# Two position biases sent earlier, three bias rows sent later, and more filler products: an eight-core decoder kernel

## Chip, cores and metric

The kernel runs on all 8 NeuronCores of one Trainium2 chip. Each core computes one element of the batch (128 tokens of width 512) with a full copy of the weights in HBM, and no core sends anything to another. The metric is the device time in microseconds of the slowest core.

## The reference, cut to what matters

Six sublayers, each added to the residual `x`, each fed by a layer norm:

```python
x = x + self_attention(_layernorm(x), int4-coded q, k, v, o weights)      # 32 heads of 128
x = x + cross_attention(_layernorm(x), context, position_bias, mask, ...)  # 32 heads, rmsnorm inside
x = x + experts(_layernorm(x), gate_w, lora_A, lora_B)                     # 8 experts, top 2, rank 64
x = x + narrow_attention(_layernorm(x), Wq, Wk, Wv, Wo)                    # 32 heads of 16
x = x + cross_attention_1(_layernorm(x), context, Wq, bq, Wkv, bkv, Wo, bo)
x = x + ffn(_layernorm(x), weight, bias, adapters chosen by lora_start_indices)
```

In the second line the scores are `q @ k.T + position_bias[head]`, masked, then a softmax. `bkv` is in the program as `bias_k` and `bias_v`, `bo` as `bias_o`, the bias of the last line as `bias_ffn`, and `lora_start_indices` as `starts`.

## The kernel before

**Weights.** All weights are cut into 77 blocks of 1 MB (128 partitions x 2048 values of 4 bytes). Their order is written down in `block_order` and counted by `NUMBER`. The SyncE (SP) queue sends each block as two halves of 512 KB into one of 5 raw slots (`WeightStream.load`, L231), after waiting until the block five places earlier is done with its slot. For self-attention blocks (integer codes) that is when TensorE has used them. For all others it is when ScalarE has rounded them to the high part (`high`, L244) and VectorE and GpSimd have computed the low part (`low`, L260 and L252). TensorE makes three products for each tile: high by high and high by low (L147), low by high (L152); self-attention uses one fp32 product instead (L163).

**Everything else that is loaded** goes through the same SP queue at places written into its program. The calls `load(n)` send all blocks below `n` first. Position bias (256 KB for the 4 heads of one step) goes into one of three slots of `head_mask`, which VectorE adds to the scores (L1281). The scales of self-attention use slots 0 and 1 of the same buffer early on, and rows of scales pass through slot 2, `bias_o` and `bias_ffn` until the last code block is dequantized (L1163).

**Order.** In self-attention (steps 0 to 9) step s uses the blocks q of step s and o of step s - 2. The last ones are q7, o5, then k0 of cross-attention, o6, v0, o7. In the first cross-attention step s uses q, k and v of a step ahead, and o of s - 2. After its last block come moe a, k1 of the second cross-attention, moe b, q of the narrow layer, v0 of the second cross-attention, o of the narrow layer, and then the second cross-attention's own steps.

**Who reads what was loaded.** `choose_adapter` on VectorE reads `starts_i` after step 3 of the first cross-attention; `values_back(0)` (VectorE, L1388) reads `bias_v` in step 3 of the narrow layer; GpSimd adds `bias_o` and `bias_ffn` to `x` at the last two norms. `bias_v` lies in the buffer `small_raw`, so its transfer waits for `small_ready` (VectorE, L1362).

**Norms.** At each of the last four norms (moe, narrow, second cross-attention, ffn) TensorE runs `stay_busy(4)`, four products of 512 columns whose result nobody reads (L621). Then it waits for the centered input from VectorE (L1183), turns it (L631), and runs one or two more such products before it waits for ScalarE's copy. ScalarE works in order: `high` of a block waits for that block's transfer even if a copy that TensorE needs is behind it.

Of the kernel before, what the change touches and what calls it, by code (L numbers as in the profile page):

```python
# [25 lines left out]
KT = D // 128  # L26
# [17 lines left out]
SELFATT, CROSS0, NARROW, CROSS1 = 0, 1, 2, 3  # L44
NORM_OF = {SELFATT: 0, CROSS0: 1, "moe": 2, NARROW: 3, CROSS1: 4, "ffn": 5}
# [41 lines left out]
NUMBER = {block: n for n, block in enumerate(ORDER)}  # L87
CODE_NUMBER = {}
# [22 lines left out]
def pool_tiles(n):  # L111

    if n in CODE_NUMBER:
        return 0
    return 1 if ORDER[n][0] == CROSS0 else 2
# [65 lines left out]
class WeightStream:  # L181
# [32 lines left out]
    def load(self, sp, end):  # L214

        for n in self._take("load", end):
            layer, kind, i = ORDER[n]
            for half in range(2):
                a, z = KT // 2 * half, KT // 2 * (half + 1)
                old = n - RAW_SLOTS  # L220
                if old in CODE_NUMBER:
                    sp.wait_ge(self.used, old + 1)
                elif old >= 0:
                    if pool_tiles(old) > a:
                        sp.wait_ge(self.pool_low, POOL_LOW_BEFORE[old] + min(pool_tiles(old), z))
                    if pool_tiles(old) < z:
                        sp.wait_ge(self.dve_low, self.vector_done(old, half))
                to = self.raw_tiles(n, a, z)
                if n in CODE_NUMBER:
                    to = to.bitcast(I32)  # L230
                sp.dma_start(to, self.dram[layer, kind][i, :, a * TILE:z * TILE]).then_inc(self.loaded[n % RAW_SLOTS][half], 16)  # L231
# [53 lines left out]
def decoder(nc, a, out):  # L285
    with ExitStack() as ctx:
        def sb(name, shape, dt=F32):
            return ctx.enter_context(nc.sbuf_tensor(name, shape, dt))

        def sem(name):  # L290
            return ctx.enter_context(nc.semaphore(name))

        stream = WeightStream(nc, ctx, a["blocks"])
# [48 lines left out]
        bias_v = small_raw[:].rearrange("p k c -> p (k c)")[:, 0:NKV * HD]  # L342
        bias_o, bias_ffn = sb("bias_o", [128, D]), sb("bias_ffn", [128, D])
# [10 lines left out]
        starts_i, starts_f = sb("starts_i", [128, n_starts], I32), sb("starts_f", [128, n_starts])  # L354
# [70 lines left out]

        x_loaded, ident_loaded, context_loaded = sem("x_loaded"), sem("ident_loaded"), sem("context_loaded")
        scales_loaded = [sem(f"scales_loaded{i}") for i in range(2)]
        rope_loaded, tables_loaded, rows_loaded = sem("rope_loaded"), sem("tables_loaded"), sem("rows_loaded")
        small_loaded, causal_loaded, bias_v_loaded = sem("small_loaded"), sem("causal_loaded"), sem("bias_v_loaded")
        head_bias_loaded = [sem(f"head_bias_loaded{i}") for i in range(3)]  # L430
        stats_step, centered_ready, norm_turned = sem("norm_step"), sem("centered_ready"), sem("norm_turned")
# [5 lines left out]
        scales_high, scales_ready, choice_ready = sem("scales_high"), sem("scales_ready"), sem("choice_ready")  # L437
# [3 lines left out]
        small_high, small_ready = sem("small_high"), sem("small_ready")  # L441
# [90 lines left out]
        for task in [t for t in tasks if t[0] == SELFATT and t[1] in "kq"] + [(NARROW, "q", 0)]:  # L532
# [4 lines left out]

        tables = [(ln_weight, "ln_weight"), (mask_bytes, "mask"), (cos1, "cos1"), (sin1, "sin1"), (kv_rows, "kv_rows"),
                  (bias_q, "bias_q"), (bias_k, "bias_k"), (up_w, "ffn_up"), (batch_number, "batch_number")]
        rows = [(bias_o, "bias_o"), (bias_ffn, "bias_ffn"), (starts_i, "starts")]  # L540

        @block.sync
        def _(sp):
            def load(end):
                for n in range(stream.next["load"], end):
                    for i, r in enumerate(SPREAD_BY_DMA):
                        if CODE_BLOCKS[r // KT] == n:
                            if i >= len(spread_rows):
                                sp.wait_ge(stream.dequantized, SPREAD_BY_DMA[i - len(spread_rows)] + 1)
                            row = a["scales0"][r // SCALE_ROWS, r % SCALE_ROWS]  # L550
                            sp.dma_start(spread_rows[i % len(spread_rows)], row.partition_broadcast(128))\
                              .then_inc(spread_loaded[i % len(spread_rows)], 16)
                    stream.load(sp, n + 1)

            sp.dma_start(ident[:], a["ident"]).then_inc(ident_loaded, 16)
            load(2)
            for to, name in ((cos0, "cos0"), (sin0, "sin0")):
                sp.dma_start(to[:], a[name]).then_inc(rope_loaded, 16)
            load(RAW_SLOTS)
            sp.dma_start(causal_raw[:], a["causal"]).then_inc(causal_loaded, 16)  # L560
            load(RAW_SLOTS + 2)
            sp.dma_start(scales_raw[:, 1, :], a["scales0"][1]).then_inc(scales_loaded[1], 16)
            load(RAW_SLOTS + 3)
            for to, name in tables:
                sp.dma_start(to[:], a[name]).then_inc(tables_loaded, 16)
            load(2 * RAW_SLOTS + 1)
            sp.dma_start(masked_scores[:], a["contextT"]).then_inc(context_loaded, 16)
            sp.dma_start(small_raw[:], a["small"]).then_inc(small_loaded, 16)
            for s in range(STEPS):
                load(NUMBER[CROSS0, "v", s])  # L570
                if s == 1:
                    sp.wait_ge(stream.dequantized, KT * len(CODE_NUMBER))
                    for to, name in rows:
                        sp.dma_start(to[:], a[name].partition_broadcast(128)).then_inc(rows_loaded, 16)
                if s >= 3:
                    sp.wait_ge(biased, s - 3 + 1)
                if s == 2:
                    sp.wait_ge(stream.dequantized, KT * len(CODE_NUMBER))
                sp.dma_start(head_mask[:, s % 3], a["position_bias"][s]).then_inc(head_bias_loaded[s % 3], 16)
                if s == 5:  # L580
                    sp.wait_ge(small_ready, 1)
                    sp.dma_start(bias_v, a["bias_v"].partition_broadcast(128)).then_inc(bias_v_loaded, 16)
            load(BLOCKS)
            for half in range(2):
                cols = slice(half * D // 2, (half + 1) * D // 2)
                sp.wait_ge(out_ready, half + 1)
                sp.dma_start(out[:, cols], x[:, cols]).then_inc(y_stored, 16)
            sp.wait_ge(y_stored, 32)
# [3 lines left out]
        def _(pe):  # L592
# [25 lines left out]
            def stay_busy(products, bank=proj0):  # L618

                for _ in range(products):  # L620
                    pe.matmul(bank, identR[:], causal4[:].rearrange("p h k -> p (h k)"), start=True, stop=True)  # L621

            def norm(number):

                waits = number > NORM_OF[CROSS0]
                if waits:
                    stay_busy(4)
                for kt in range(KT):
                    if kt % 2 == 0:
                        pe.wait_ge(centered_ready, 2 * number + kt // 2 + 1)  # L630
                    last = pe.transpose(norm_banks[kt // 2][:, kt % 2 * 128:(kt % 2 + 1) * 128],  # L631
                                        centered[:, kt * 128:(kt + 1) * 128], ident[:])
                    if kt % 2:
                        last.then_inc(norm_turned, 1)
                if waits:
                    stay_busy(2 if number == NORM_OF["moe"] else 1)
# [153 lines left out]
            def turn_k(task):  # L790

                layer, _, i = task
                if layer == SELFATT:
                    pe.wait_ge(rotated, ROTATIONS[task])
                else:
                    wait_read(pe, task)
                    if layer == CROSS1 and i > 0:
                        pe.wait_ge(k_ready, K_TURNS[task] - 1)
                turn(turn0 if layer == SELFATT else turn1, k_tok, k_turned)
# [340 lines left out]
        def _(dve):  # L1140
            steps_done = {stats_step: 0, gate_step: 0, adapter_step: 0}

            def chain(instruction, on):

                steps_done[on] += 1
                instruction.then_inc(on, 1)
                dve.wait_ge(on, steps_done[on])
# [225 lines left out]

            def choose_adapter():

                dve.wait_ge(rows_loaded, 16 * len(rows))
                chain(dve.tensor_copy(starts_f[:], starts_i[:]), adapter_step)
                chain(dve.tensor_tensor(begun[:], batch_number[:].broadcast_to([128, n_starts]), starts_f[:], ALU.is_ge),
                      adapter_step)
                chain(dve.tensor_reduce(begun_count[:], begun[:], AX.X, ALU.add), adapter_step)  # L1380
                chain(dve.tensor_tensor(adapter_on[:], begun_count[:].broadcast_to([128, ADAPTERS]), adapter_number[:],
                                        ALU.is_equal), adapter_step)
# [342 lines left out]
```

## Time and profile before

| | us |
|---|---|
| median of 3 runs, slowest core | 406.99 (406.28 to 410.52) |
| the profiled execution, whole | 410.28 |
| its span on core 7, the slowest | 408.7 |
| spans of cores 0 to 7 | 404.1, 406.3, 406.4, 403.4, 404.2, 405.9, 407.0, 408.7 |
| TensorE busy, of core 7's span | 374.9 (92%) |
| VectorE / ScalarE / GpSimd busy | 292.7 / 240.2 / 146.5 |
| bytes moved by DMA | 89.44 MB, mean 219 GB/s |

The profiled execution took 1.6 us beyond its span, and was 3.3 us over the median of the runs. Times in the rows below count from the start of the span of the core that is shown, core 7 unless another is named. A matmul's row gives the time from its start to its modelled end, so neighbours overlap.

### The profile page before, as it was taken

What the parts mean: (1) busy time and instruction counts of PE and PEld (TensorE: products, weight loads), DVE (VectorE), ACT (ScalarE), POOL (GpSimd) and SP (SyncE); (2) the same over time, 40 slices, a digit from 0 to 9 for tenths busy, and PEclk for the clock granted to TensorE, in tenths of its full rate; (3) what the DMA queues carried; (4) which work ended last, traced back from release to release, by engine and by line L of the source; (5) the groups of instructions that cost most, each with busy time, mean ns of one, the idle gap of its engine ahead of it and who ended that gap; (6) DMA issues with size and microseconds to landing.
All of it is one profiled execution on the core that took longest, in us unless ns stands there. A gap on an engine that the chain in (4) does not pass through costs nothing.

```text
span 408.7 us, 6469 instructions; the slowest of 8 cores (403.4 to 408.7 us)
## 1 busy us (share of the span) xinstructions
PE 374.9 (92%) x1713; PEld 269.5 (66%) x1713; DVE 292.7 (72%) x432; ACT 240.2 (59%) x542; POOL 146.5 (36%) x111
## 2 busy tenths in 40 slices
PE   1999998999999789889999989898899899999986
PEld 0554554555566567668878878686578577777764
DVE  0779567775575898779999969755794568887741
ACT  4013333444674678777878879466673468888530
POOL 0012111110323534344425467553800377656301
PEclk9999999999999899999999999989999999999998
DMA  6999899697889999999999999753375069980000
GB/s 198 290 285 255 189 293 267 172 255 226 242 273 234 283 283 310 317 284 296 334 305 311 289 343 303 237 151 103 105 194 167 1 183 212 253 281 1 2 0 26
DMA packets 28178, 89.44 MB, mean 219 GB/s; under 512 B 4288, under 2 KB 5056, under 8 KB 28144
## 3 DMA queue, kind: packets, MB, share of 16 engines
q1 hardware_dynamic: 27856, 88.52, 74.4%
q10 hardware_dynamic: 288, 0.52, 0.5%
q8 instruction: 15, 0.25, 0.3%
q14 instruction: 19, 0.16, 0.2%
HBM read 88.76 MB, written 0.26 MB: 218 GB/s over the span
## 4 chain that ended last, share of the span: by engine, by line
PE 69%; DMA 14%; DVE 7%; issue 5%; ACT 4%; SPq 1%; DVEq 0%; ACTq 0%; POOL 0%; POOLq 0%
PE proj_bank L147 12%; PE y_bank L163 8%; PE y_bank L147 8%; PE proj_bank L152 6%; DMA weights_raw<-weights_q 5%; PE proj_bank L163 5%; PE score_bank L754 4%; DMA weights_raw<-weights_o 4%; PE y_bank L152 3%; PE turn_bank L608 3%; PE outT_bank L776 3%; PE probsT_bank L608 3%; DMA weights_raw<-weights_v 3%; DVE weights_split L260 2%; DMA head_mask<-in_scales 2%
## 5 line engine op out<-in xcount | busy, mean ns | idle before, releaser
L252 POOL TENSOR_TENSOR weights_split<-weights_raw,weights_split 128x512 fp32r<-128x512 f32 x82 | 124.1, 1528 | 111.4 <-ACT weights_split L244 111.2
L244 ACT ACTIVATE weights_split<-weights_raw 128x1024 fp32r<-128x1024 f32 x114 | 116.7, 1054 | 32.0 <-DMA weights_raw<-weights_v 10.9
L260 DVE TENSOR_TENSOR weights_split<-weights_raw,weights_split 128x512 fp32r<-128x512 f32 (+1 forms) x89 | 118.2, 1361 | 14.6 <-ACT weights_split L244 12.8
L163 PE MATMUL y_bank<-weights_raw,v_step 128*128 128x512 f32 x88 | 44.0, 598 | 0.0
L147 PE MATMUL proj_bank<-weights_split,contextT 128*128 128x512 f32 x160 | 42.4, 405 | 0.7 <-DVE v_step L1372 0.7
L147 PE MATMUL proj_bank<-weights_split,xT 128*128 128x512 f32 x144 | 39.7, 420 | 3.2 <-ACT xT L943 2.0
L147 PE MATMUL y_bank<-weights_split,outT 128*128 128x512 f32 x144 | 36.8, 397 | 1.1 <-ACT outT L1116 0.6
L1533 POOL TENSOR_TENSOR q_tok<-direct,crossed 128x512 f32<-128x512 f32 x9 | 11.8, 1308 | 70.5 <-DVE crossed L1242 70.0
L147 PEld LDWEIGHTS proj_bank<-weights_split,contextT 128*128 128x128 f32 x160 | 29.4, 188 | 8.2 <-issue 2.1
L973 ACT ACTIVATE probs<-score_bank,neg_max 128x128 f32<-128x128 f32 x74 | 26.2, 367 | 13.5 <-DVE neg_max L1284 13.4
L147 PEld LDWEIGHTS proj_bank<-weights_split,xT 128*128 128x128 f32 x144 | 27.2, 199 | 9.2 <-issue 4.1
L147 PEld LDWEIGHTS y_bank<-weights_split,outT 128*128 128x128 f32 x144 | 26.6, 188 | 8.5 <-issue 2.3
L163 PE MATMUL proj_bank<-weights_raw,v_step 128*128 128x512 f32 x64 | 31.8, 592 | 0.0
L1284 DVE TENSOR_REDUCE neg_max<-score_bank 128x4 f32<-128x512 f32 (+1 forms) x19 | 12.8, 674 | 22.9 <-PE score_bank L754 21.3
L964 ACT ACTIVATE probsT<-probsT_bank 128x512 f32<-128x512 f32 (+1 forms) x24 | 13.8, 575 | 23.2 <-PE probsT_bank L608 23.1
L1163 DVE SCALAR_TENSOR_TENSOR weights_raw<-weights_raw,proj_bank 128x512 f32<-128x512 int32 x28 | 19.1, 682 | 7.0 <-DMA weights_raw<-weights_q 4.9
L163 PEld LDWEIGHTS y_bank<-weights_raw,v_step 128*128 128x128 f32 x88 | 16.3, 192 | 10.3 <-issue 9.1
L603 PE MATMUL proj_bank<-scales,row_choice 128*128 128x512 f32 x28 | 18.6, 663 | 4.9 <-DVE scales L1397 3.8
L1000 ACT ACTIVATE qT<-turn_bank 128x512 f32<-128x512 f32 x17 | 10.1, 594 | 20.7 <-PE turn_bank L608 20.7
L152 PE MATMUL proj_bank<-weights_split,contextT 128*128 128x512 f32 x80 | 22.2, 399 | 0.0
L152 PE MATMUL y_bank<-weights_split,outT 128*128 128x512 f32 x72 | 20.8, 411 | 0.0
L754 PEld LDWEIGHTS score_bank<-kT_all,qT 128*128 128x128 f32 x124 | 15.7, 191 | 7.5 <-issue 7.5
(228 smaller groups left out, 651.9 us busy)
## 6 DMA issues: line engine op xcount, KB each, us to landing
weights_raw<-weights_q SPq DMA_DIRECT2D x50, 512.0 KB, 8.6
weights_raw<-weights_o SPq DMA_DIRECT2D x50, 512.0 KB, 7.0
weights_raw<-weights_k SPq DMA_DIRECT2D x24, 512.0 KB, 11.1
weights_raw<-weights_v SPq DMA_DIRECT2D x24, 512.0 KB, 10.6
head_mask<-in_position_bias SPq DMA_DIRECT2D x8, 256.0 KB, 9.2
head_mask<-in_scales SPq DMA_DIRECT2D x4, 256.0 KB, 8.3
weights_raw<-weights_moe_a SPq DMA_DIRECT2D x2, 512.0 KB, 12.5
weights_raw<-weights_moe_b SPq DMA_DIRECT2D x2, 512.0 KB, 10.7
```

The lines of the kernel that those rows point to most:

```text
L147: pe.matmul(out, stationary(HI, kt), moving(part, kt), start=first and kt == 0 and part == HI, stop=False, skip_group_check=True)
L152: done = pe.matmul(out, stationary(LO, kt), moving(HI, kt), start=False, stop=last and kt == KT - 1, skip_group_check=True)
L163: done = pe.matmul(out, stationary(kt), moving(kt), start=first and kt == 0, stop=last and kt == KT - 1, skip_group_check=True)
L244: act.activation(self.split_tiles(n, HI, half * h, half * (h + 1)), self.raw_tiles(n, half * h, half * (h + 1)), ACT.Copy).then_inc(self.h ...
L252: pool.tensor_tensor(self.split_tiles(n, LO, t, t + 1), self.raw_tiles(n, t, t + 1), as_f32(self.split_tiles(n, HI, t, t + 1)), ALU.subtra ...
L260: dve.tensor_tensor(self.split_tiles(n, LO, a, z), self.raw_tiles(n, a, z), as_f32(self.split_tiles(n, HI, a, z)), ALU.subtract).then_inc( ...
L603: pe.matmul(bcast_bank(r), row_choice[:, row:row + 1].broadcast_to([128, 128]), scales[:, r // SCALE_ROWS, :], start=True, stop=True).then ...
L608: last = pe.transpose(bank[:, h * 128:(h + 1) * 128], tok[:, h * 128:(h + 1) * 128], ident[:])
L754: last = pe.matmul(bank[:, h * 128:(h + 1) * 128], qT[:, h, :], keys, start=not masks, stop=True, skip_group_check=True)
L964: act.activation(probsT[:, cols_of(heads)], turned_probs(layer, s, part)[0][:, cols_of(heads)], ACT.Copy)\
L973: last = act.activation(probs_slot(layer, s)[:, h * S:(h + 1) * S], src[:, h * S:(h + 1) * S], ACT.Exp, bias=neg_max[:, slot(layer, s), h: ...
L1163: dve.scalar_tensor_tensor(raw, raw.bitcast(I32), 8.0, row, ALU.subtract, ALU.mult)\
```

## The change

It does four things:

- The position bias of steps 0 and 1 is sent right after block q7 and right after block o5 of self-attention. Before, they followed o6 and, behind a wait for the last dequantized block and three more transfers, q0 of cross-attention.
- `starts` gets a semaphore of its own and is sent early, after the eleventh block. The rows `bias_o` and `bias_ffn` (256 KB each when spread over 128 partitions) are sent before the first q block of the second cross-attention.
- `bias_v` (512 KB spread over 128 partitions), with its wait for `small_ready`, moves from behind the position bias of step 5 to behind the q block of the narrow layer.
- The unread products ahead of the centered input become 7 instead of 4 at the experts' norm, and 6 instead of 4 at the three norms after it.

```diff
--- before.py
+++ after.py
@@ -425,7 +425,8 @@
 
         x_loaded, ident_loaded, context_loaded = sem("x_loaded"), sem("ident_loaded"), sem("context_loaded")
         scales_loaded = [sem(f"scales_loaded{i}") for i in range(2)]
-        rope_loaded, tables_loaded, rows_loaded = sem("rope_loaded"), sem("tables_loaded"), sem("rows_loaded")
+        rope_loaded, tables_loaded, rows_loaded = sem("rope_loaded"), sem("tables_loaded"), sem("bias_rows_loaded")
+        starts_loaded = sem("starts_loaded")
         small_loaded, causal_loaded, bias_v_loaded = sem("small_loaded"), sem("causal_loaded"), sem("bias_v_loaded")
         head_bias_loaded = [sem(f"head_bias_loaded{i}") for i in range(3)]
         stats_step, centered_ready, norm_turned = sem("norm_step"), sem("centered_ready"), sem("norm_turned")
@@ -537,7 +538,7 @@
 
         tables = [(ln_weight, "ln_weight"), (mask_bytes, "mask"), (cos1, "cos1"), (sin1, "sin1"), (kv_rows, "kv_rows"),
                   (bias_q, "bias_q"), (bias_k, "bias_k"), (up_w, "ffn_up"), (batch_number, "batch_number")]
-        rows = [(bias_o, "bias_o"), (bias_ffn, "bias_ffn"), (starts_i, "starts")]
+        rows = [(bias_o, "bias_o"), (bias_ffn, "bias_ffn")]
 
         @block.sync
         def _(sp):
@@ -564,22 +565,24 @@
             for to, name in tables:
                 sp.dma_start(to[:], a[name]).then_inc(tables_loaded, 16)
             load(2 * RAW_SLOTS + 1)
+            sp.dma_start(starts_i[:], a["starts"].partition_broadcast(128)).then_inc(starts_loaded, 16)
             sp.dma_start(masked_scores[:], a["contextT"]).then_inc(context_loaded, 16)
             sp.dma_start(small_raw[:], a["small"]).then_inc(small_loaded, 16)
             for s in range(STEPS):
-                load(NUMBER[CROSS0, "v", s])
-                if s == 1:
-                    sp.wait_ge(stream.dequantized, KT * len(CODE_NUMBER))
-                    for to, name in rows:
-                        sp.dma_start(to[:], a[name].partition_broadcast(128)).then_inc(rows_loaded, 16)
+                load(NUMBER[CROSS0, "v", s] if s >= 2 else NUMBER[SELFATT, "qo"[s], 7 - 2 * s] + 1)
+                if s == 0:
+                    sp.wait_ge(scales_ready, 2)
                 if s >= 3:
                     sp.wait_ge(biased, s - 3 + 1)
                 if s == 2:
                     sp.wait_ge(stream.dequantized, KT * len(CODE_NUMBER))
                 sp.dma_start(head_mask[:, s % 3], a["position_bias"][s]).then_inc(head_bias_loaded[s % 3], 16)
-                if s == 5:
-                    sp.wait_ge(small_ready, 1)
-                    sp.dma_start(bias_v, a["bias_v"].partition_broadcast(128)).then_inc(bias_v_loaded, 16)
+            load(NUMBER[NARROW, "q", 0] + 1)
+            sp.wait_ge(small_ready, 1)
+            sp.dma_start(bias_v, a["bias_v"].partition_broadcast(128)).then_inc(bias_v_loaded, 16)
+            load(NUMBER[CROSS1, "q", 0])
+            for to, name in rows:
+                sp.dma_start(to[:], a[name].partition_broadcast(128)).then_inc(rows_loaded, 16)
             load(BLOCKS)
             for half in range(2):
                 cols = slice(half * D // 2, (half + 1) * D // 2)
@@ -624,7 +627,7 @@
 
                 waits = number > NORM_OF[CROSS0]
                 if waits:
-                    stay_busy(4)
+                    stay_busy(7 if number == NORM_OF["moe"] else 6)
                 for kt in range(KT):
                     if kt % 2 == 0:
                         pe.wait_ge(centered_ready, 2 * number + kt // 2 + 1)
@@ -1373,7 +1376,7 @@
 
             def choose_adapter():
 
-                dve.wait_ge(rows_loaded, 16 * len(rows))
+                dve.wait_ge(starts_loaded, 16)
                 chain(dve.tensor_copy(starts_f[:], starts_i[:]), adapter_step)
                 chain(dve.tensor_tensor(begun[:], batch_number[:].broadcast_to([128, n_starts]), starts_f[:], ALU.is_ge),
                       adapter_step)
```

## Rows read from the trace of the kernel before

**Rows 1.** Page: TensorE's clock and DMA share, tenths, 40 slices of the span.

```profile
PEclk9999999999999899999999999989999999999998
DMA  6999899697889999999999999753375069980000
```

**Rows 2.** Page: the chain that ended last, share of the span by engine.

```profile
PE 69%; DMA 14%; DVE 7%; issue 5%; ACT 4%; SPq 1%; DVEq 0%; ACTq 0%; POOL 0%; POOLq 0%
```

**Rows 3.** Windows: busy us PE, PEld, DVE, ACT, POOL; clock, DMA share, GB/s.

```profile
120.00:180.00 60.00, 51.93 (x239) 38.99 (x238) 45.69 (x60) 41.67 (x67) 24.11 (x16) 0.97 1.00 292
...
200.00:210.00 10.00, 9.32 (x53) 7.73 (x52) 9.70 (x11) 7.70 (x10) 4.78 (x3) 1.00 1.01 338
...
230.00:240.00 10.00, 8.94 (x51) 7.38 (x51) 6.76 (x7) 7.67 (x10) 6.80 (x4) 1.00 1.02 346
```

**Rows 4.** Timeline of PE: start, us, operation, [idle before it and releaser].

```profile
175.75 1.13 PE L768 MATMUL outT_bank<-probsT,v_step 128*128 128x128 f32 x8 [2.87 <-ACT probsT L964]
...
205.65 1.13 PE L768 MATMUL outT_bank<-probsT,v_step 128*128 128x128 f32 x8 [0.68 <-ACT probsT L964]
...
236.36 0.91 PE L768 MATMUL outT_bank<-probsT,v_step 128*128 128x128 f32 x6 [1.06 <-ACT probsT L964]
```

**Rows 5.** Waits of PE, core 6: 125 to 240, then 198 to 210.

```profile
PE proj_bank L147 <- ACT xT L943: 3.1, 1, 3.1
...
PE outT_bank L768 <- ACT probsT L964: 2.9, 1, 2.9
```

**Rows 6.** Timeline of the SP queue: start, us, transfer issued.

```profile
121.74 1.19 SPq L579 DMA_DIRECT2D head_mask<-in_position_bias  x1
123.74 1.28 SPq L231 DMA_DIRECT2D weights_raw<-weights_v  x2
...
183.53 0.83 SPq L231 DMA_DIRECT2D weights_raw<-weights_v  x2
...
246.34 1.45 SPq L231 DMA_DIRECT2D weights_raw<-weights_v  x2
```

**Rows 7.** DMA issued at 113:117, 120:123, 246:248: size, us to landing.

```profile
weights_raw<-weights_q SPq DMA_DIRECT2D x2, 512.0 KB, 10.1
...
head_mask<-in_position_bias SPq DMA_DIRECT2D x1, 256.0 KB, 9.4
...
weights_raw<-weights_v SPq DMA_DIRECT2D x2, 512.0 KB, 8.3
```

**Rows 8.** Timeline of ACT: high halves of three v blocks.

```profile
134.72 1.06 ACT L244 ACTIVATE weights_split<-weights_raw 128x1024 fp32r<-128x1024 f32 x1 [1.23 <-DMA weights_raw<-weights_v]
...
192.35 1.06 ACT L244 ACTIVATE weights_split<-weights_raw 128x1024 fp32r<-128x1024 f32 x1 [1.98 <-DMA weights_raw<-weights_v]
...
265.86 2.01 ACT L244 ACTIVATE weights_split<-weights_raw 128x1024 fp32r<-128x1024 f32 x2
```

**Rows 9.** Waits of the SP queue, 170 to 185: total, times, longest.

```profile
SPq L581 <- DVE small_w L1362: 3.7, 1, 3.7
```

**Rows 10.** Timeline of PE around the last four norms.

```profile
262.48 1.17 PE L621 MATMUL proj_bank<-causal,identR 128*128 128x512 f32 x4
264.60 0.41 PE L631 MATMUL turn_bank<-ident,centered 128*128 128x128 f32 x2 [0.95 <-DVE centered L1183]
...
268.12 2.98 PE L147 MATMUL proj_bank<-weights_split,xT 128*128 128x512 f32 x8
...
282.45 0.41 PE L631 MATMUL turn_bank<-ident,centered 128*128 128x128 f32 x2 [0.78 <-DVE centered L1183]
...
316.47 2.10 PE L147 MATMUL y_bank<-weights_split,outT 128*128 128x512 f32 x8
...
321.00 0.41 PE L631 MATMUL turn_bank<-ident,centered 128*128 128x128 f32 x2 [0.57 <-DVE centered L1183]
...
397.36 0.41 PE L631 MATMUL turn_bank<-ident,centered 128*128 128x128 f32 x2 [0.55 <-DVE centered L1183]
...
399.73 3.67 PE L147 MATMUL y_bank<-weights_split,xT 128*128 128x512 f32 x8
```

## The prediction

> **What bounds the kernel now.** I read the page first, then the windows, then the timelines of the stretches in which TensorE stops. The chain that ended last lies on TensorE for 69% and on transfers for 14% [rows 2], so most of the span is a queue of products, and time can be won only where that queue stops. The page's slices show where this could be: the DMA engines are at nine tenths or more for 13 slices on end (10.2 us each), from 123 to 255 us, and TensorE's clock is below nine tenths in three slices, at 133, 266 and 399 us [rows 1]. The window 120 to 180 says it in numbers: TensorE is busy for 51.9 of 60 us, the DMA share is 1.00, and 292 GB/s arrive [rows 3]. So in the first third of cross-attention the kernel waits for weights. Two further windows, 200 to 210 and 230 to 240, have the same DMA share with TensorE at 9.3 and 8.9 of 10 us [rows 3].
>
> The stops themselves: on core 7 TensorE stands for 2.87 us at 175.75, 0.68 us at 205.65 and 1.06 us at 236.36, each time for ScalarE's copy of the turned probabilities [rows 4]. That copy isn't slow. ScalarE works in order and stands before a `high` whose block hasn't landed: it waited 1.23 us for v1 at 134.72, with the layer's input behind that, and 1.98 us for v5 at 192.35 [rows 8]. Core 6 has the same pattern with other sizes, 3.1 us at the layer's input and 2.9 us near 206 [rows 5]. The DMA queue is the bound, and TensorE's waits are where it shows.
>
> **Part 1: two biases and the rows leave the stretch.** Before, 768 KB (`bias_o`, `bias_ffn`, position bias of step 1) and the 2 KB of `starts` stand in the SP queue directly ahead of block v1, which is issued at 123.74 [rows 6]. That is 0.79 MB. At the stretch's mean of 292 GB/s it is 2.7 us. The bounds come from two rows. From below, at the best rate of the windows shown, 346 GB/s [rows 3], it is 2.3 us. From above: block q0, issued from 114.9 on, lands 10.1 us later, about 125.4; the position bias, issued at 121.74, lands after 9.4 us, at 131.1 [rows 6, 7]. So 5.7 us pass between the two landings. I take 2.7, because part of the 5.7 is a spell in which any transfer would be slow, and because v1 can't be issued before 123.74 in either kernel: its slot is held by o6 until TensorE has used it. The `wait_ge(dequantized)` that falls away ahead of the rows gives nothing for the same reason.
>
> The Trainium skill (HBM Reference, Specifications) gives each core about 358 GB/s when both cores of a pair read; by that figure 0.79 MB would be an estimated 2.2 us. The windows here stay under it, at 292 to 346 [rows 3].
>
> What the moved transfers cost where they go: the position biases of steps 0 and 1 are sent after q7 and o5, about 82 to 89 us, in slices that are at eight and nine tenths and in which TensorE doesn't stop; 256 KB is 0.9 us at 292 GB/s, and cross-attention's blocks ahead of v0 are loaded several us before they are rounded. I cost this at nothing; without that cover it is 0.9 us each. `starts` is 2 KB. `bias_o` and `bias_ffn` come after the narrow layer's blocks, about 250 us.
>
> **Part 2: `bias_v` leaves as well.** Its 512 KB are 0.52 MB, 1.8 us at 292 GB/s and 1.5 at 346. With it goes a wait. The SP queue stood 3.7 us for `small_ready` [rows 9], and block v5 behind it was issued only at 183.53 [rows 6], the block for which ScalarE then waited 1.98 us [rows 8]. The 3.7 us are the bound from above, if the whole delay of v5 counts. I take 1.8, since the DMA engines had other work for most of that wait.
>
> At the new place the queue carries 1.05 MB more between 243 and 260 us, 3.6 us at 292 GB/s. Block v0 of the second cross-attention is the first behind it. It is issued at 246.34 and lands 8.3 us later, at 254.6 [rows 6, 7], and ScalarE rounds it at 265.86 [rows 8]. The cover is 11 us; `bias_v` itself is read only in the narrow layer, about 300 us. Cost nothing; without that cover, 3.6 us.
>
> **What arrives at TensorE.** Core 7: the stop at 175.75 ends when o1 has landed, and that is 2.7 us earlier; the stops at 205.65 and 236.36 together are 1.74 us, which the 1.8 of part 2 removes. Sum 4.4 us. Core 6 has 2.9 us at 206 to give, so it gains 2.7 + 1.8 = 4.5. VectorE is next: it is busy 9.7 of 10 us at 200 to 210 [rows 3], so this stretch can't be squeezed much further.
>
> **Part 3: the products.** From 262.48 on, four take 1.17 us to their end (0.23 us each in steady flow), and TensorE then stands 0.95, 0.78, 0.57 and 0.55 us before the four norms' turns [rows 10]. Three more at the experts are 0.70 us and two more at the others 0.47 us. All fit, the last two with 0.1 us to spare, so the direct cost is zero. What they can give is the clock. After the stop at the experts, the eight products at 268.12 take 2.98 us; at full clock such eight take 2.10 [rows 10]. That is 0.9 us lost. The eight at 399.73 take 3.67, 1.6 us lost. Both lie in the slices with the lower granted clock [rows 1], and 3.67 against 2.10 is most of the way to the factor two between the two levels (1.2 and 2.4 GHz). If the fuller queue keeps the clock, core 7 gains 2.5 us, and other cores gain nothing, since most of them had no such stretch.
>
> The Trainium skill (TensorE: Matmul & The Clock Gate, Part 1) says that the half clock is the default and activity releases it. The rows agree that the two drops follow a stop with little work around it; for core 7 the sum without that rule would be 2.5 us less gain, and core 6 sets the end either way.
>
> **Sum.** In the profiled execution core 7 goes from 408.7 to 408.7 - 4.4 - 2.5 = 401.8 and core 6 from 407.0 to 402.5. Core 6 becomes the slowest; with the 1.6 us beyond the span this is 404.1 against 410.28. But that execution was 3.3 us over the median, and core 7's two clock drops are most of this. A median execution has the 4.5 us to win and not the drops: 406.99 - 4.5 = 402.5.
>
> **Rivals.** (a) Only the bytes at the best rate, or VectorE becomes the limit. Core 6 and 7 then keep part of their stops after 200. For it: VectorE's 9.7 of 10. Against it: TensorE's own stops at 205 to 240 show that weights are late there too. Price: part 2 gives nothing, and part 1 its lower bound, 2.3: 404.7.
> (b) The slow spell belongs to the rows. Then part 1 gives up to 5.7 and part 2 up to 3.7, cut by what stops there are: on core 6 3.1 + 2.9 = 6.0: 401.0, and one stretch at the low clock less would make it 400.1 (0.9 us, as above). For it: 5.7 us between the two landings; against it: v1 can't start before 123.74.
> (c) Nothing arrives: the stretch is limited by memory that eight cores share and the spells move. 406.5.
> (d) The other side: the added products hold the queue. At half clock one takes 0.47 us instead of 0.23. If the clock is low when the block ahead of a norm ends, seven take 3.3 us where 1.9 are free (0.93 for four and the stop of 0.95), and six take 2.8 where 1.5 to 1.7 are: 1.4 + 3 x 1.2 = 5.0 us. It decides against the change only when all four norms are met so and the relief stays under 1 us; with none, 406.99 + 5.0 = 412. Against it: the clock is full ahead of all four in the trace.
>
> **How the numbers follow.** Forecast (4.5 us, between 3.8 and 5.5) 55%; (a) 23%; (b) 11%; (c) 7%; (d) 4%. The predicted time is the forecast's, 402.5. The low end reaches to the end of (b), 400.0; the high end takes in (a) and stops short of (c), 406.0. A measurement of this kernel can tell about 1% from no change, so the border is at 402.9, and it cuts the forecast: 3.8 gives 403.2 and 5.5 gives 401.5. Two thirds of the forecast's and all of (b)'s chance are faster, with a little for clock drops avoided on whichever core is last: 0.5. Within 1%: a third of the forecast, (a), (c): 0.45. Slower: 0.05, from (d).
>
> **What the changed kernel's profile would show.** Position biases issued near 83 and 90, and no row transfer between 115 and 240. The second half of v1 rounded near 132 and not at 134.72, and so no longer in front of the layer's input; v5 issued near 176 and not 183.5. The stop before the attention product at 175.75 nearly as long as before but ending at 173, those near 206 and 236 gone, and the experts' norm about 4.5 us earlier. Stops before the four norms' turns of 0.25, 0.31, 0.10 and 0.08 us, and eight products of 2.1 us after them. The prediction is wrong if the DMA share in 120 to 180 stays at 1.00 with v1 to o1 landing as late as before, if VectorE's share goes over 9.8 and TensorE's stops reappear behind it, or if ScalarE waits for a block after 250.

## The result

Over 22 executions on the chip's eight cores the changed kernel has a median of 405.34 us, the kernel before 409.06 over as many. The ratio is 0.9901, with a 95% interval of 0.9881 to 0.9920: 4.0 us less (3.3 to 4.9), right at the border of 1%. The kernel before was 2.1 us over the 406.99 of its first three runs, so 402.5 was 2.8 us under the measured time, while the forecast gain of 4.5 us was off by 0.5. The comparison leaves out executions in which a die ran at a lower clock.

The profiled execution took 407.72 us. Its core 7 has a span of 406.2 us (408.7 before), the other cores 400.0 to 403.7 (403.4 to 407.0). The page of the changed kernel, clock and DMA rows, and the chain by engine, which answer to [rows 1, 2]:

```profile
PEclk9999999999999989999999999999999999999999
DMA  6998799778777999999999999973365048980000
...
PE 67%; DMA 11%; DVE 10%; issue 5%; ACT 5%; DVEq 0%; POOL 0%; ACTq 0%; POOLq 0%; SPq 0%
```

Two of the three slices with a lower clock are gone, those near 266 and 399 us, and the chain holds fewer transfers (11% for 14%) and more VectorE (10% for 7%). The windows of [rows 3], now, in the same columns:

```profile
120.00:130.00 10.00, 10.00 (x35) 5.98 (x34) 5.45 (x7) 6.51 (x11) 2.37 (x2) 1.00 0.71 223
...
220.00:230.00 10.00, 9.16 (x50) 7.55 (x49) 9.90 (x11) 7.23 (x16) 3.39 (x3) 1.00 0.97 333
...
120.00:180.00 60.00, 53.53 (x245) 40.18 (x244) 48.92 (x62) 42.59 (x71) 22.83 (x16) 0.97 0.93 294
```

From 120 to 180 us as many bytes arrive (294 and 292 GB/s), but the DMA share is 0.93 and no longer 1.00: the queue has room (over the eight cores, 0.97 to 1.00 before and 0.92 to 0.98 now). VectorE, the third engine column, is busy 9.90 of 10 us at 220 to 230. From 180 to 240 us it is nearly full on every core. Core 6, first before and then now:

```profile
180.00:240.00 60.00, 57.05 (x304) 47.61 (x303) 54.68 (x63) 47.84 (x82) 28.88 (x17) 1.00 0.99 299
```

```profile
180.00:240.00 60.00, 58.31 (x309) 48.05 (x308) 58.58 (x68) 47.02 (x85) 29.47 (x17) 1.00 0.96 301
```

Before, VectorE had 58.7 of these 60 us on cores 0 and 3 and 53.9 to 55.6 on the other six; now it has 58.2 to 58.7 on all eight.

The SP queue of the changed kernel, core 7 (start, us, transfer), which answers to [rows 6]:

```profile
84.11 0.38 SPq L579 DMA_DIRECT2D head_mask<-in_position_bias  x1
...
90.62 0.42 SPq L579 DMA_DIRECT2D head_mask<-in_position_bias  x1
...
124.96 0.80 SPq L231 DMA_DIRECT2D weights_raw<-weights_v  x2
...
179.02 1.42 SPq L231 DMA_DIRECT2D weights_raw<-weights_v  x2
```

Block v5 leaves at 179.02 and not at 183.53; the forecast was 176. The stops of TensorE on this core, which answer to [rows 4]:

```profile
141.98 0.71 PE L147 MATMUL proj_bank<-weights_split,contextT 128*128 128x512 f32 x2 [2.60 <-DVE weights_split L260]
...
175.35 0.35 PE L771 MATMUL outT_bank<-probsT,v_step 128*128 128x128 f32 x1 [1.95 <-ACT probsT L967]
...
203.48 0.63 PE L611 MATMUL probsT_bank<-ident,probs 128*128 128x128 f32 x4 [0.72 <-DVE probs L1300]
...
221.24 1.02 PE L771 MATMUL outT_bank<-probsT,v_step 128*128 128x128 f32 x7 [0.84 <-ACT probsT L967]
```

One of them is new. The projection with v1 now waits 2.60 us for VectorE's low half of that block, where before TensorE had stood for ScalarE's copy of the input. Core 6, for comparison with [rows 5], 125 to 240 us:

```profile
PE proj_bank L147 <- DVE weights_split L260: 2.7, 1, 2.7
PE outT_bank L771 <- ACT probsT L967: 1.2, 2, 0.8
...
PE proj_bank L147 <- ACT xT L946: 0.2, 1, 0.2
```

The wait for the input went from 3.1 to 0.2 us, the longest for the turned probabilities from 2.9 to 0.8. Core 7 gained less there. Its stop at 175.75 fell from 2.87 to 1.95 us but ends at 175.35, not at 173 as forecast, and stops of 0.72 and 0.84 us stand at 203.48 and 221.24, where none were forecast. Part of this is that self-attention took this core 134.6 us and not 133.4.

Before the four norms and behind them, on core 7, as in [rows 10]:

```profile
264.19 0.41 PE L634 MATMUL turn_bank<-ident,centered 128*128 128x128 f32 x2 [0.27 <-DVE centered L1186]
...
267.02 2.08 PE L147 MATMUL proj_bank<-weights_split,xT 128*128 128x512 f32 x8
...
281.44 0.41 PE L634 MATMUL turn_bank<-ident,centered 128*128 128x128 f32 x2 [0.32 <-DVE centered L1186]
...
320.00 0.41 PE L634 MATMUL turn_bank<-ident,centered 128*128 128x128 f32 x2
...
396.37 0.41 PE L634 MATMUL turn_bank<-ident,centered 128*128 128x128 f32 x2
...
398.74 2.10 PE L147 MATMUL y_bank<-weights_split,xT 128*128 128x512 f32 x8
```

The stops are 0.27 and 0.32 us and then too short to be printed, and the eight products behind take 2.08 and 2.10 us in place of 2.98 and 3.67.

**Where the time went, on all cores.** The first turn of the centered input (L631 before, L634 now) marks the start of each layer on every core. It cuts the span into three stretches: self-attention, the first cross-attention, and the rest from the experts on. Means of the eight cores of each profiled execution, and the number of cores with a stretch at half clock after the experts' input:

| kernel | self-attention | cross-attention | rest | cores at half clock in the rest |
|---|---|---|---|---|
| before | 132.5 | 130.6 | 142.7 | 2 |
| changed | 132.3 | 127.9 | 142.0 | 0 |

So 2.7 us come from cross-attention and 0.6 from the rest; in the kernel before, a core took either 142.1 to 142.2 us for the rest or 144.1 to 144.2. Cross-attention did not shrink by the same amount everywhere: on core 6 it went from 133.1 to 127.0 us, on core 7 from 131.2 to 129.6, and on core 0, the shortest before, from 127.5 to 128.6. What went is mostly the long cores: 127.5 to 133.1 us before, 127.0 to 129.6 now. One caution: with such a spread before, a mean of eight is good to about 0.6 us (an estimate from that spread). This table is used below beside the ratios, not in place of them.

### The profile page after: what moved, and what is told of

The parts are those of the page before. It is cut to its first block, busy times and chain, and to the rows that moved or that the text cites. A ratio compares the mean times of both kernels' runs of the same rounds, so it can differ in the third digit from the quotient of the medians.

```text
span 406.2 us, 6487 instructions; the slowest of 8 cores (400.0 to 406.2 us)
## 1 busy us (share of the span) xinstructions
PE 374.8 (92%) x1722; PEld 269.1 (66%) x1722; DVE 300.8 (74%) x432; ACT 239.0 (59%) x542; POOL 147.7 (36%) x111
## 4 chain that ended last, share of the span: by engine, by line
PE 67%; DMA 11%; DVE 10%; issue 5%; ACT 5%; DVEq 0%; POOL 0%; ACTq 0%; POOLq 0%; SPq 0%
PE proj_bank L147 10%; PE y_bank L163 9%; PE y_bank L147 7%; PE proj_bank L163 6%; PE proj_bank L152 5%; PE score_bank L757 4%; DMA weights_raw<-weights_o 4%; PE y_bank L152 3%; PE outT_bank L779 3%; DVE weights_split L260 3%; PE turn_bank L611 3%; DMA weights_raw<-weights_v 3%; PE probsT_bank L611 3%; ACT weights_split L244 2%; DMA weights_raw<-weights_k 2%
## 5 line engine op out<-in xcount | busy, mean ns | idle before, releaser
L260 DVE TENSOR_TENSOR weights_split<-weights_raw,weights_split 128x512 fp32r<-128x512 f32 (+1 forms) x89 | 123.2, 1422 | 11.0 <-ACT weights_split L244 9.1
L147 PE MATMUL proj_bank<-weights_split,contextT 128*128 128x512 f32 x160 | 43.6, 414 | 3.8 <-DVE weights_split L260 2.6
L147 PE MATMUL proj_bank<-weights_split,xT 128*128 128x512 f32 x144 | 37.5, 402 | 1.4 <-DVE v_all L1391 1.0
L976 ACT ACTIVATE probs<-score_bank,neg_max 128x128 f32<-128x128 f32 x74 | 26.2, 367 | 13.5 <-DVE neg_max L1287 13.4
L147 PEld LDWEIGHTS proj_bank<-weights_split,xT 128*128 128x128 f32 x144 | 25.7, 188 | 7.0 <-issue 2.3
L152 PE MATMUL proj_bank<-weights_split,contextT 128*128 128x512 f32 x80 | 22.5, 403 | 0.0
L1166 DVE SCALAR_TENSOR_TENSOR weights_raw<-weights_raw,turn_bank 128x512 f32<-128x512 int32 x28 | 19.1, 683 | 2.4 <-PE turn_bank L606 2.1
```

Of the source, the lines that this page charges most:

```text
L147: pe.matmul(out, stationary(HI, kt), moving(part, kt), start=first and kt == 0 and part == HI, stop=False, skip_group_check=True)
L152: done = pe.matmul(out, stationary(LO, kt), moving(HI, kt), start=False, stop=last and kt == KT - 1, skip_group_check=True)
L260: dve.tensor_tensor(self.split_tiles(n, LO, a, z), self.raw_tiles(n, a, z), as_f32(self.split_tiles(n, HI, a, z)), ALU.subtract).then_inc( ...
L976: last = act.activation(probs_slot(layer, s)[:, h * S:(h + 1) * S], src[:, h * S:(h + 1) * S], ACT.Exp, bias=neg_max[:, slot(layer, s), h: ...
L1166: dve.scalar_tensor_tensor(raw, raw.bitcast(I32), 8.0, row, ALU.subtract, ALU.mult)\
```

## Experiments

Each kernel was timed against the kernel before on the same chip. Effects in us are the ratio times 410.

**Products alone.**

```diff
 # kernel before
-                    stay_busy(4)
+                    stay_busy(7 if number == NORM_OF["moe"] else 6)
```

> The kernel before with only the added unread products (7 at the experts' norm, 6 at the three after it). Theory: they fit into the stops of 0.95, 0.78, 0.57 and 0.55 us, so they cost nothing, and no core has a stretch of low clock after 260 us; where such a stretch sat on the slowest core it was worth up to 2 us, in the median 0 to 1 us faster (ratio 0.997 to 1.0). Rival: they hold the queue, each norm starts 0.2 us or more later, and the ratio is 1.002 or more.

Ratio 0.9991 (0.9960 to 1.0022): no loss, and no gain that can be told. No core is at half clock in the rest, and all eight take 142.0 to 142.2 us there; cross-attention is as before (mean 130.2).

**Transfers alone.**

```diff
 # changed kernel
-                    stay_busy(7 if number == NORM_OF["moe"] else 6)
+                    stay_busy(4)
```

> The changed kernel with the unread products back at four: only the transfers are moved. Theory: nearly all of the gain is here, 3 to 4 us (ratio 0.990 to 0.993), and some cores show a stretch of low clock after 260 us again. Rival (the clock made the gain): ratio 0.997 or more.

Ratio 0.9921 (0.9893 to 0.9949), 3.2 us faster; cross-attention 127.8 on average. Four of eight cores are at half clock in the rest, and they take 143.6 to 144.2 us there against 141.9 to 142.1. The eight products at the experts' input and at the last layer on such a core (core 0, start, us):

```profile
263.03 3.37 PE L147 MATMUL proj_bank<-weights_split,xT 128*128 128x512 f32 x8
```

```profile
395.06 3.39 PE L147 MATMUL y_bank<-weights_split,xT 128*128 128x512 f32 x8
```

**The rows alone**, 0.52 MB and `starts`.

```diff
 # kernel before
-                    for to, name in rows:
-                        sp.dma_start(to[:], a[name].partition_broadcast(128)).then_inc(rows_loaded, 16)
...
+            load(NUMBER[CROSS1, "q", 0])
+            for to, name in rows:
+                sp.dma_start(to[:], a[name].partition_broadcast(128)).then_inc(rows_loaded, 16)
             load(BLOCKS)
```

> The kernel before with only bias_o and bias_ffn moved among the experts and starts moved early; both position biases and bias_v stay. 0.52 MB leave the stretch ahead of v1. Theory (bytes ahead of a queue that is never empty): 1.8 us less, ratio 0.995 to 0.996. Rival (slow broadcast rows): 3 us or more. Rival (VectorE takes over at once): under 1 us.

Ratio 0.9936 (0.9901 to 0.9971), 2.6 us. Cross-attention takes 127.9 us on average, the whole change's figure, from two transfers. By their bytes they were worth 1.8, which the interval (1.2 to 4.1 us) still holds. The position bias of step 1, issued at the same place in both kernels, lands after 4.9 to 6.5 us on the eight cores here; behind the two rows it took 8.5 to 13.5.

**bias_v alone.**

```diff
 # kernel before
-                if s == 5:
-                    sp.wait_ge(small_ready, 1)
-                    sp.dma_start(bias_v, a["bias_v"].partition_broadcast(128)).then_inc(bias_v_loaded, 16)
+            load(NUMBER[NARROW, "q", 0] + 1)
+            sp.wait_ge(small_ready, 1)
+            sp.dma_start(bias_v, a["bias_v"].partition_broadcast(128)).then_inc(bias_v_loaded, 16)
```

> The kernel before with only bias_v and its wait moved behind the narrow layer's q block. Theory: 1.5 to 1.8 us less, ratio about 0.996, the stops of TensorE near 206 us gone and those up to 176 us as before. Rival (its wait of 3.7 us counts in full): 3 us or more. Rival (no part of the path): 0 to 0.5 us.

Ratio 0.9996 (0.9954 to 1.0038), cross-attention 130.2: nothing that can be told. The stops after 180 us did change. Core 5, waits of TensorE from 180 to 262 us, first the kernel before and then this one:

```profile
PE outT_bank L768 <- ACT probsT L964: 2.1, 2, 1.3
...
PE probsT_bank L608 <- DVE probs L1297: 0.2, 1, 0.2
```

```profile
PE outT_bank L768 <- ACT probsT L964: 0.8, 1, 0.8
PE probsT_bank L608 <- DVE probs L1297: 0.7, 1, 0.7
```

One stop of 1.3 us goes and one of 0.7 us for VectorE's normalized probabilities comes. Summed over all stops between 180 us and the experts' input, a core has 3.2 us on average before and 2.8 with bias_v moved. The changed kernel has 2.8 with four products and 2.1 with the added ones, and these 0.7 us are only the stop ahead of the experts' norm, now filled with unread products. So moving bias_v took 0.4 us out, and most of what stood there was never the transfers'.

**bias_v's bytes moved, its wait kept.**

```diff
 # on top of bias_v alone
+                if s == 5:
+                    sp.wait_ge(small_ready, 1)
```

> The kernel before with the transfer of bias_v moved, but with the SP queue still waiting for small_ready behind the position bias of step 5. It parts the 0.52 MB from the 3.7 us wait. If the bytes are what counts, it is as fast as moving both; if the wait counts, it is 1 us or more slower than moving both and close to the kernel before.

Ratio 1.0000 (0.9976 to 1.0024), cross-attention 130.1. Where moving both gains nothing that can be told, this run can't part the bytes from the wait.

**The two position biases alone**, at their new places; rows and bias_v stay.

```diff
 # kernel before
-                load(NUMBER[CROSS0, "v", s])
-                if s == 1:
+                if s < 2:
+                    load(NUMBER[SELFATT, "qo"[s], 7 - 2 * s] + 1)
+                if s == 0:
+                    sp.wait_ge(scales_ready, 2)
+                if s == 2:
+                    load(NUMBER[CROSS0, "v", 1])
...
+                if s >= 2:
+                    load(NUMBER[CROSS0, "v", s])
```

> The kernel before with only the position biases of steps 0 and 1 sent after q7 and o5; rows and bias_v stay. 0.26 MB leave the stretch ahead of v1. Theory (bytes): 0.9 us less, ratio 0.998. Rival (nothing): ratio 1.0. Rival (the early place delays self-attention's blocks): slower, with stops of TensorE between 85 and 120 us.

Ratio 0.9978 (0.9951 to 1.0004), 0.9 us, as the bytes give, though the interval reaches zero. Self-attention stays at 132.4 us.

**The rows sent twice**, a second time at the old place.

```diff
 # changed kernel
+                if s == 2:
+                    load(NUMBER[CROSS0, "v", 1])
+                    sp.wait_ge(stream.dequantized, KT * len(CODE_NUMBER))
+                    for to, name in rows:
+                        sp.dma_start(to[:], a[name].partition_broadcast(128)).then_inc(extra_loaded, 16)
...
+            sp.wait_ge(extra_loaded, 32)      # ahead of the rows at their new place
```

> The changed kernel with bias_o and bias_ffn sent a second time at the old place ahead of v1, 0.52 MB more, results unchanged. Theory (bytes): 1.8 us slower than the changed kernel, and the wait of TensorE for the low half of v1 near 138 us grows or turns into a wait for ScalarE's copy of the input. Rival (VectorE is the bound there now): under 0.5 us slower.

Ratio 0.9950 (0.9924 to 0.9976) where the changed kernel has 0.9901 (0.9881 to 0.9920): 2.0 us slower than the changed kernel, with about 1.3 either way, since the two were not timed side by side. Cross-attention takes 129.1.

**The same bytes as plain tiles.** In place of the two spread rows, two 256 KB tiles with 128 different rows of 2 KB.

```diff
 # on top of the rows sent twice
-                    for to, name in rows:
-                        sp.dma_start(to[:], a[name].partition_broadcast(128)).then_inc(extra_loaded, 16)
+                    for i, (to, name) in enumerate(rows):
+                        sp.dma_start(to[:].rearrange("p (h k) -> p h k", h=G), a["position_bias"][i]).then_inc(extra_loaded, 16)
```

> The changed kernel with 0.52 MB more ahead of v1, but two plain 256 KB tiles (the position biases of steps 0 and 1, 128 different rows of 2 KB) in place of the two rows that are spread over 128 partitions; results unchanged. The same bytes as spread rows cost 1.3 us of the mean between the two inputs. If it is the bytes, the plain tiles cost the same, 1.0 to 1.6 us. If reading one row 128 times is slow in itself, they cost under 0.7 us.

Ratio 0.9888 (0.9862 to 0.9914), no slower than the changed kernel, which has 0.9890 (0.9847 to 0.9933) beside it; cross-attention 127.6. These two intervals alone leave about 2 us either way. Against the spread rows (0.9950) the plain tiles are 2.5 us faster, with 1.5 either way, each by its ratio to the kernel before on its own chip. So at this place the form of the transfer cost time and not only its bytes. Core 3 of both, transfers issued from 117 to 121.5 us (size, us to landing) and the window 119 to 132, first with spread rows and then with plain tiles:

```profile
bias_o<-in_bias_o SPq DMA_DIRECT2D x1, 256.0 KB, 8.3
bias_ffn<-in_bias_ffn SPq DMA_DIRECT2D x1, 256.0 KB, 12.0
...
119.00:132.00 13.00, 13.00 (x46) 7.99 (x45) 7.37 (x11) 5.38 (x7) 3.91 (x2) 1.00 1.00 169
```

```profile
bias_o<-in_position_bias SPq DMA_DIRECT2D x1, 256.0 KB, 4.8
bias_ffn<-in_position_bias SPq DMA_DIRECT2D x1, 256.0 KB, 5.7
...
119.00:132.00 13.00, 12.92 (x48) 8.37 (x47) 7.63 (x10) 8.03 (x13) 5.20 (x3) 0.95 0.92 239
```

The engines are fully busy with the spread rows (share 1.00) and deliver 169 GB/s; with plain tiles they are less busy and deliver 239. Core 3 is the clearest case: over the eight cores the same window has 169 to 258 GB/s (mean 222) with spread rows and 239 to 290 (mean 275) with plain tiles. On all of them the second transfer lands after 7.6 to 12.0 us as a spread row and after 5.2 to 7.5 as a plain tile.

**Rows and products only**, with the changed kernel once more beside it.

```diff
 # kernel with the rows alone
-                    stay_busy(4)
+                    stay_busy(7 if number == NORM_OF["moe"] else 6)
```

> Only bias_o, bias_ffn and starts moved, and the added products; both position biases and bias_v stay where they were. Moving the rows alone already brought the mean time from the first cross-attention's input to the experts' input from 130.6 to 127.9 us, as much as all moves together. Theory (a floor of about 127 us that VectorE and TensorE set): it equals the changed kernel within 0.3% (0.990 to 0.993). Rival (the moves add up): 1 to 1.5 us slower than the changed kernel.

> The changed kernel once more, as the measure for the other three on the same chip. Ratio to the kernel before 0.988 to 0.992, mean time from the layer-1 input to the experts' input near 127.9 us over the eight cores.

Ratio 0.9903 (0.9874 to 0.9932) against the changed kernel's 0.9890 (0.9847 to 0.9933); cross-attention 128.3 against 127.8. By these figures the position biases and bias_v add about 0.5 us once the rows are gone; the intervals would hide up to some 2 us.

**VectorE's order, toward a better kernel.** Its update of x took 1.75 us at 134.57 on core 6 and stood ahead of the low halves of v1, for which TensorE waits 2.7 us. Here it comes after step 0.

```diff
 # changed kernel; on VectorE, in norm()
-                dve.wait_ge(factor_ready, number + 1)
-                if rms:
-                    dve.wait_ge(rstd_ready, 1)
-                    chain(dve.scalar_tensor_tensor(x[:], centered[:], rstd[:], x[:], ALU.mult, ALU.add), stats_step)
+                if not rms:
+                    dve.wait_ge(factor_ready, number + 1)
...
                 cross_attention_step(CROSS0, s)
+                if s == 0:
+                    add_normed()      # the two removed lines
```

> The changed kernel with VectorE's update of x by the rms-normed input (1.75 us at 134.6 on core 6) moved from ahead of the low halves of v1 to after step 0 of cross-attention. Theory: the wait of 2.7 us of TensorE for the low half of v1, new in the changed kernel on six of eight cores, shrinks by 1.7 us to about 1 us, and the kernel is 1 to 1.7 us faster than the changed one (ratio to the kernel before about 0.987). Rival (VectorE is full up to 240 us, so the same work only comes later): under 0.4 us.

> The kernel with VectorE's update of x moved behind step 0 once more, since in its first call all executions had at least one die at a lower clock and gave no ratio. On undisturbed cores the time between the two inputs was 126.4 to 128.4 us. Theory: 0.5 us faster than the changed kernel where no die is disturbed, ratio 0.987 to 0.989. Rival: no difference, and the lower clock comes back in most executions, so that its median is over the changed kernel's.

The first time the median was 419.19 us and no ratio could be formed: in each of the six executions two or more neighbouring cores had a mean granted clock of 0.93 or less. The second time, on another chip, the ratio is 0.9883 (0.9854 to 0.9912), beside 0.9890 for the changed kernel; the medians are 406.29 and 405.92. No difference. Why shows in the waits of core 5, 130 to 180 us, first the changed kernel, then this one:

```profile
PE proj_bank L147 <- DVE weights_split L260: 2.7, 1, 2.7
...
PE probsT_bank L611 <- DVE probs L1300: 0.3, 1, 0.3
```

```profile
PE probsT_bank L611 <- DVE probs L1303: 3.1, 1, 3.1
...
PE proj_bank L147 <- DVE weights_split L260: 0.3, 1, 0.3
```

The wait moved down VectorE's queue, from v1's low half to the probabilities, 2.7 + 0.3 before and 0.3 + 3.1 now. No version measured here beats the changed kernel by more than the measurement can tell.

## Why the prediction was right, and where a step missed

**The bound: right.** Transfers set the pace at the start of cross-attention. Taking 0.5 MB out gave 2.6 us, putting it back cost 2.0, and the experts' input came 2.9 us earlier on the mean core. The sum was worked out for two cores, and on neither does it hold: core 6 was to go from 407.0 to 402.5 and went to 400.3, core 7 was to go from 408.7 to 401.8 and went to 406.2. There cross-attention gave 1.6 us of the 4.4 forecast and the rest 2.1 of the 2.5, while self-attention took 1.2 us more.

**Part 1, the term of 2.7 us: its size was too small and its reason only half right.** I priced the 0.79 MB at the stretch's mean rate. The rows alone are worth 2.6 us by the ratio and 2.7 by the table, for 0.52 MB, or 1.8 by that rate, and the biases add 0.9: 3.5 us together, if they added up; all transfers moved together gave 3.2. The bound from above rested on 5.7 us between two landings, and I put most of this down to a spell in which anything would be slow. The plain tiles speak for the cause that rival (b) named, at less than its price: part of the spell belongs to the rows. The DMA share of 1.00 in [rows 3] didn't show it, because the share is the same whether 292 or 169 GB/s arrive.

**Part 2, the term of 1.8 us: wrong.** Moving bias_v gave 0.2 us with an interval of 1.7 either way, which by itself doesn't exclude 1.8, and 0.4 us in the mean of cross-attention. The stops do exclude it: they shrank by 0.4 us on the mean core. The step that failed is that I handed it the stops near 206 and 236 whole. On all eight cores of the changed kernel the same stops remain, 0.7 us near 200 for VectorE's probabilities and 0.8 us near 217 for ScalarE's copy, with VectorE busy 98% of the stretch. Core 7 had 1.9 us of such stops from 180 to 240 before and has 1.6 now. That is rival (a)'s mechanism, at the size of this term and not of the whole.

**The total: near by luck in part.** Part 1 was 0.8 us too low and part 2 was 1.6 too high, which leaves 3.7; moved together, the transfers gave 3.2. The products, forecast at nothing in a median execution, make up the other 0.8 of the 4.0. So 4.5 and 4.0 us lie close because misses offset each other, and not because each term held.

**What is late next: named, not priced.** I wrote that VectorE is next and then took its 9.7 of 10 us as harmless. One of the prediction's own signs of being wrong, VectorE over 9.8 with stops of TensorE behind it, has come true: 9.90 of 10 us at 220 to 230, with 0.84 us at 221.24. Cores 0 and 3 had VectorE at 58.7 of 60 us already before, and their cross-attentions, 127.5 and 128.9 us, were the shortest; the other six were brought near to them. So VectorE is the likely limit near 127 us, but no run here made it faster, and so the limit itself isn't shown. The DMA share, 0.95 to 0.99 from 180 to 240 us, wouldn't tell. The stop before v1's product is 2.6 to 2.7 us on five of eight cores and 1.6 to 1.7 us on the other three (the expectation above counted six). The update of x, 1.75 us, is only first in it, as its move showed.

**The moved transfers' new places: right.** Self-attention takes 132.3 us against 132.5 on average. In [rows 1] the slice at 82 to 92 us is at nine tenths and the next at seven, not at eight and nine, which changes nothing in the cost. After 250 us no engine waits for a transfer, and the rest is 141.9 to 142.2 us on all cores.

**Part 3: right in cost and effect on core 7, too narrow on the others.** The stops shrank to 0.27 and 0.32 us and then to nothing, against 0.25, 0.31, 0.10 and 0.08 forecast. Among the profiled executions with four products, six kernels on eight cores, 17 of 48 cores have a stretch at half clock after the experts' input; with the added products, in seven executions, 0 of 56. (The first profile of the kernel with the later update of x, four of whose cores ran at 0.81 for a while, has one of 8.) A core with such stretches takes 1.5 to 2.2 us more in the rest. I said that other cores would gain nothing; the chance that the slowest core has one is what makes products worth something, 0.8 us between the transfers alone and the changed kernel, less than the intervals (0.9893 to 0.9949 and 0.9881 to 0.9920) can part. The Trainium skill (TensorE: Matmul & The Clock Gate, Part 1) has activity releasing the half clock; these counts agree.

**Rivals (c) and (d)** are out: 4.0 us arrived, and the products alone cost nothing that can be told (0.9991).

Left open: how much of the 2.0 us is the spread row's own slowness on one core and how much is eight cores reading at once, since no run had fewer cores; whether bias_v's spread rows would cost more in a stretch without VectorE's limit; and why the kernel with the later update of x ran at a lower clock the first time.

## What to carry to other kernels

Price a transfer that stands ahead of a full queue between two bounds, its bytes and the time between the landings around it: here 2.3 and 5.7 us for 0.79 MB, of which the 0.52 MB of rows alone brought 2.6. A share of 1.00 with a low rate points to a transfer that is slow in itself, and one run with the same bytes in another pattern tells. Before counting a stop as won, compare the cores: what even the fastest of them has will stay, and the engine that is full there is next. Here, fillers that fit into a known stop cost nothing that could be told and removed a chance event from the slowest core.

## What the runs showed of the hardware

One 2 KB row of HBM spread over 128 partitions, 256 KB, took 7.6 to 12.0 us to land as the second of two on eight cores, and 128 different rows 5.2 to 7.5 us at the same place; from 119 to 132 us the bytes of all transfers came at 169 and 239 GB/s on core 3, and at 222 and 275 on the mean core.

The last four kernels timed (plain tiles, rows and products, the changed kernel again, the later update of x again) ran on another chip than the other experiments. There, six to eight cores of each show stretches at a granted clock of 0.81, most of them about 4 to 15 us long and first near 130 us, a level that no core showed in the trace of the kernel before. The first profile of the later update of x has the same level for 162 us on cores 2 to 5, while the other four cores ran without it. The Trainium skill (TensorE: Matmul & The Clock Gate, Part 1) tells of a peak-current limit at 13/16, which is 0.81, that takes the whole die when three of its cores run dense products, and lasts as long as the load. The traces agree in the level and not in the rest: here it came and went while the products ran on, and it took two neighbouring cores of a die and could leave the other two.
